# Eight additional in-projection products ahead of each token tile's sixteen

**Profiler page.** How to read it: one execution, slowest core, us unless ns; L and a number is a source line. 1 busy time by engine, 2 the same in 40 slices (tenths; PEclk the granted TensorE clock), 3 DMA queues, 4 the chain that set the end, 5 groups by cost and what they waited for, 6 DMA issues and landing times.

```text
span 2046.6 us, 28351 instructions; the slowest of 8 cores (2035.8 to 2046.6 us)
## 1 busy us (share of the span) xinstructions
PE 1965.9 (96%) x9244; PEld 954.7 (47%) x9358; DVE 1359.7 (66%) x1500; ACT 1095.1 (54%) x1165; POOL 469.6 (23%) x445
## 2 busy tenths in 40 slices
PE   3778999999999999999999999999999999999998
PEld 3766444444444444444444444444444444444443
DVE  6998323224787785565663655589888876788784
ACT  3987766564444446667775646664434432344341
POOL 0003001000233333242420685282011111011101
PEclk8887789999999999999999999999999999999999
DMA  9999979995899997999997898995466758767561
GB/s 311 338 340 333 309 251 299 331 318 177 275 298 306 294 305 219 290 296 301 302 308 262 284 330 279 323 295 169 154 236 219 239 179 273 263 209 248 177 215 62
DMA packets 154445, 543.27 MB, mean 265 GB/s; under 512 B 21564, under 2 KB 66620, under 8 KB 118364
## 3 DMA queue, kind: packets, MB, share of 16 engines
q1 hardware_dynamic: 56540, 371.93, 55.5%
q0 software_dynamic: 29152, 85.63, 13.7%
q10 hardware_dynamic: 68608, 83.91, 12.0%
HBM read 445.83 MB, written 95.55 MB: 265 GB/s over the span
## 4 chain that ended last, share of the span: by engine, by line
PE 91%; DVE 3%; DMA 2%; issue 1%; ACT 1%; DVEq 1%; SPq 0%; POOLq 0%; ACTq 0%
PE ps L893 60%; PE ps L965 26%; PE ps L1029 3%; DMA stg<-w1B 1%; PE ps L815 1%; PE ps L840 1%; DVE at L1067 1%; DMA wq<-w3B 1%; DVE at L1052 1%; DVE at L1075 1%; DVE at L1061 0%; DVEq L1053 0%; PE ps L827 0%; ACT qx L1475 0%; ACT stg L1482 0%
## 5 line engine op out<-in xcount | busy, mean ns | idle before, releaser
L893 PE MATMUL ps<-qx,wq 128*128 128x512 bf16 x5518 | 1231.8, 384 | 8.4 <-DVE at L1349 1.7
L893 PEld LDWEIGHTS ps<-qx,wq 128*128 128x128 fp8e4 x5632 | 555.9, 99 | 683.4 <-issue 71.4
L1486 ACT ACTIVATE stg<-stg,th 128x2048 int16<-128x2048 f32 x131 | 259.8, 1994 | 65.8 <-DMA stg<-w2B 32.1
L1482 ACT ACTIVATE stg<-stg 128x2048 f32<-128x2048 f32 x117 | 223.0, 1911 | 56.0 <-DMA stg<-w2B 34.9
L1616 ACT ACTIVATE at<-at,th 128x512 f32<-128x512 f32 x176 | 126.1, 717 | 228.6 <-DVE at L1334 226.1
L1334 DVE TENSOR_TENSOR at<-ps,at 128x512 f32<-128x512 f32 x128 | 88.1, 689 | 229.2 <-PE ps L893 183.7
L965 PE MATMUL ps<-at,qx 128*128 128x512 fp8e4 x1056 | 235.8, 379 | 0.1
L1195 DVE TENSOR_TENSOR stg<-stg,ev 128x1536 int16<-128x1536 f32 (+1 forms) x120 | 191.7, 1622 | 36.7 <-DMA stg<-h_scr 35.6
L1349 DVE TENSOR_TENSOR at<-ps,at 128x512 f32<-128x512 f32 x176 | 120.9, 687 | 125.0 <-PE ps L893 117.8
L1318 DVE TENSOR_TENSOR ps<-ps,ha 128x512 f32<-128x512 f32 x172 | 120.4, 700 | 124.7 <-ACT ha L1517 112.4
L1517 ACT ACTIVATE ha<-at 128x512 f32<-128x512 f32 x176 | 109.4, 622 | 171.7 <-DVE at L1349 160.0
(11 more groups left out here) (177 smaller groups left out, 1982.8 us busy)
## 6 DMA issues: line engine op xcount, KB each, us to landing
stg<-w2B SPq DMA_DIRECT2D x88, 1024.0 KB, 12.4
stg<-w1B SPq DMA_DIRECT2D x83, 1024.0 KB, 13.6
stg<-w3B SPq DMA_DIRECT2D x81, 1024.0 KB, 10.6
stg<-h_scr SPq DMA_DIRECT2D x60, 768.0 KB, 6.0
h_scr<-at ACTq DMA_DIRECT2D x176, 256.0 KB, 9.7
stg<-h_scr SPq DMA_DIRECT2D x60, 640.0 KB, 5.9
at<-bc_scr POOLq DMA_DIRECT2D x64, 384.0 KB, 10.7
a_scr<-at ACTq DMA_DIRECT2D x72, 256.0 KB, 16.3
```

Source lines behind the costliest of these rows:

```text
L893: return pe.matmul(bank(u)[:], wq_s((m, hb))[:, j:j + 128], qx[:, o:o + 512], start=(c == 0), stop=(c == NCC - 1))
L1482: sc.activation(stg_s(p), stg_s(p), AF.Abs, accum_out=mcol(p)).then_inc(s_pc, 1)
L1486: sc.activation(stgi(p), stg_s(p), AF.Copy, scale=wscale(PIECES[p][1])).then_inc(s_pc, 1)
```

**Starting point.**

- three runs, us: 2036.33, 2043.92, 2145.73
- median, us: 2043.92
- profiled execution, us: 2048.17
- its spans by core, us: 2035.8 to 2046.6 (core 4 the slowest)
- its mean granted TensorE clock, cores 0 to 7: 0.970 to 0.975
- TensorE matmul busy, core 4: 1965.9 us (96%)
- VectorE / ScalarE busy, core 4: 1359.7 us (66%) / 1095.1 us (54%)
- in-projection (L815): 16 tiles x 16 products, shown as 512 matmul records
- x and w loads: DMA share, 50 to 150 us: 1.00
- TensorE / VectorE / ScalarE busy, 75 to 100 us: 17.8 / 23.5 / 21.9 us

**Reference program.**

```python
xn = _layernorm(x, axis=-1)
# branch s: recurrent
h = layer_norm(xn, ln_w, ln_b) @ in_proj_W.T          # (L, 2048) @ (2048, 96)
h = silu(conv3(h) + conv_b)
y = ssm(h, ...)                                       # selective scan, 16 states
s = y @ out_proj_W.T + xn
# branch g: feed-forward
wq = clip(round(w / mean(|w|)), -1, 1)                # w1, w3: 5632 x 2048; w2: 2048 x 5632
aq = round(a * 127 / max|a|)                          # per token
g = silu(bitlinear(silu(bitlinear(xn, w1)) * bitlinear(xn, w3), w2))
out = x + s * g
```

**Change tried.** In front of the sixteen products of a tile, `in_proj` issues eight more: the same weights and data as the first eight, into the same PSUM quarter, each with start and stop set. The first of the sixteen has start set and overwrites the result. Nothing waits for the eight and they signal nothing. They stand behind the waits for the folded weights, for the bank and for the tile's copies.

```diff
             if t % 4 == 0 and g >= 2:
                 pe.wait_ge(s_ipe, g - 1)
             pe.wait_ge(s_zev, 4 * t + 4)
+            for c in range(8):
+                pe.matmul(ps[6 + g % 2][0:D, o:o + 128], inproj_sb[:, c * D:(c + 1) * D],
+                          zT(t)[:, c, :], start=True, stop=True)
             for c in range(NCC):
                 ins = pe.matmul(ps[6 + g % 2][0:D, o:o + 128],
                                 inproj_sb[:, c * D:(c + 1) * D], zT(t)[:, c, :],
```

**Effect.** Run time went up by 0.61%.

| | before | with the change |
|---|---|---|
| median of six executions, us | 2042.49 | 2054.89 |
| lowest, us | 2036.33 | 2052.27 |
| ratio | | 1.0061, interval 1.0033 to 1.0089 |
| profiled execution, us | 2048.17 | 2053.13 |
| its cores 0 to 7, us | 2041.5, 2038.0, 2040.1, 2041.6, 2046.6, 2043.0, 2035.8, 2039.1 | 2051.6, 2046.9, 2031.9, 2025.5, 2033.7, 2025.1, 2031.4, 2025.9 |

The kernel became 0.6% slower, while six of its eight cores became faster in the profiled execution. (Executions in which one die ran some per cent slower than the other, in one case of the kernel before with all its four cores at a mean granted clock of 0.81, are left out of every ratio.)

The account below looks back on a forecast made before the run. The prologue was taken as bound by VectorE up to about 150 us and by TensorE from about 155 us. Delay and give-back summed to +13 - 15 = -2 us, giving 2042 us, range 2030 to 2059.

Parts of the forecast that it names:

- the prologue's delay: In the prologue: extra products on TensorE's chain and in some middle tiles end it 11 to 15 us later.
- the give-back: Low-clock stretch: busier TensorE in the prologue brings it 30 to 60 us earlier, returning 8 to 18 us on the slowest core.
- Its own price: Feed-forward products after 205 us: the stretch costs 0.19 x 115 = 22 us on core 4, 0.19 x 70 = 13 on core 6.
- The forecast's way to the slower side: Stretch stays, or begins earlier and lasts as long; the whole delay of 13 us and more remains, about 2058 us.

**Why the prediction was wrong.**

**The main cause.** The change costs what it adds behind about 128 us, less the idle time that TensorE had there, and on a core that keeps its stretch at the lower clock almost all of that stays to the end. (Each core of the kernel before has one such stretch, about 160 us at a granted clock of 0.81, which reaches from the prologue into the feed-forward products.) On core 0, the slowest of the changed kernel, eight in-projections lie behind that point, 8 x 2.13 = 17 us of extra products at a granted clock of 0.81; TensorE had idled 5.3 us between 127 and 185 us and with the change did not idle there at all; the first feed-forward product moved from 202.5 to 213.5 us, by 11.0, and the core's end by 10.1 us. From there on TensorE is nearly full to the end (1835 of 1850 us from 200 us on), so the delay stays. Another 1.3 us came off because the transposes at 150 us no longer ran at the half clock behind an idle time (3.60 us before, 2.27 with the change); the tile at 123 us started 0.8 us later. With the extra products of tiles 0 to 7 alone the kernel did not become slower (ratio 0.9990, interval 0.9961 to 1.0019, the first feed-forward product at 202.4 to 205.0 us); with those of tiles 8 to 15 alone that product came at 211.2 to 213.4 us, the median core 7.5 us later, against 9.0 us for the whole change in another session. With the stretch, the products of the last three tiles were not run alone, so how the 9 us split between them (3 x 2.13 = 6.4 us) and the tiles ahead of them is worked out and not shown.

**The size of the prologue's delay** was forecast as 11 to 15 us, with 13 in the sum. It was 11.0 us on core 0, and 8 to 11 us when both kernels ran side by side. This term was right in mechanism and a little large.

**The step that failed is the give-back.** The forecast said that a busier TensorE brings the stretch at 0.81 on 30 to 60 us earlier, out of the feed-forward products, and puts 15 us against the 13. Its own price, 0.19 us for each us of the stretch, gives 6 to 11 us for such a move and not the 8 to 18 that it books, so with 13 us of delay even the move itself would have left the kernel 2 to 7 us slower. The move did not come. On core 0 the stretch was settled at 131 us before and at 132 us after, and over at 291 and 293 us: nothing came back. In a second pair of profiles the kernel before had the stretch from 80 to 106 us on, depending on the core, and the changed kernel from 131 to 132 us on all eight cores: later, not earlier. The stretch was taken to follow load. The traces show no such thing: from 50 to 115 us TensorE's busy time on core 0 rose from 50.9 to 59.4 us of 65, with no earlier onset. If the slowest core of each profile is compared, core 4 before and core 0 after, some of the delay did come back: the first feed-forward product is 8.7 us later (204.8 to 213.5) and the end 5.0 us (2046.6 to 2051.6), where the stretch ended at 293 us and not at 320. These two executions do not stand for the rule: the median of the kernel rose by 12 us.

**What was read wrongly** is one execution taken for the rule. In the profile before, the stretch began between 127 and 160 us, and the slowest core was one of the two with the latest (over at 321 us), so an earlier one looked like the gain to be had. In the other profiled execution of the same kernel it began at 80 to 106 us. A place that varies this much from one execution to the next is no term for a sum.

**What did come back, came back where it does not count.** On six cores of the first profile of the change the stretch was missing altogether; core 3 started its feed-forward products 2.4 us late and ended 16.1 us early (2041.6 to 2025.5). The metric is the slowest core, and in each execution of the change that the ratio rests on at least cores 0 and 1 had the stretch, to go by their mean clock (granted clock 0.974 to 0.978 against 0.987 to 0.991). The forecast's way to the slower side, the stretch stays and the whole delay remains, about 2058 us, is what happened, at 2055.

**The clock sets the price.** In a session in which 0.81 came only in short pulses, the products of tiles 8 to 15 alone moved the first feed-forward product by about 6 us, and those of the last three tiles alone by as much: 3 x 1.85 = 5.5 us, and the ones ahead of them found idle time (TensorE idled 10 us from 130 to 185 us with the last three tiles' products alone, and 0.2 us with those of tiles 8 to 15). The first kernel was 0.15% slower (interval 0.05 to 0.25%), the second 0.11%, which is not clear of noise. The full change itself was not run in such a session, but on the six cores of its first profile that had no stretch the first feed-forward product came only 2.2 to 4.4 us later than on the same cores before, which had the stretch. Doubled to sixteen extra products, the change made the kernel 1.45% slower even in the session without the stretch, because TensorE then needs 10.9 us for a tile in the mean against VectorE's 9.5 to 10.2 and is the bound of nearly every tile.

**What stays open** is what starts the stretch, why six cores of one profile of the change lacked it, and why it came in some sessions only. In 48 of the 50 stretches in seven profiles, the core had come back from the half clock (1.2 of 2.4 GHz) one to eight microseconds earlier; the two others, in the changed kernel with 20 more products ahead of tile 7, entered it within a microsecond of their neighbours without having been at the half clock since 54 us. Returns without a stretch behind them are more frequent still. All ten stretches of the full change's two profiles followed the return at 124 to 128 us; on seven of those ten cores TensorE had not fallen to the half clock between 55 and 118 us, where every core of the kernel before had in both of its profiles. So a busier TensorE may well put the onset later and not earlier, but no run shows that it does: with extra products ahead of tiles 0 to 7 alone the stretch began at 54 us on two cores, 101 us on two and 131 to 133 us on four. The Trainium skill, "TensorE: Matmul & The Clock Gate", section "Part 1: The HAM clock gate (the "warmup" mystery)", describes a peak-current limiter at 13/16 of the clock that takes a whole die once a third core on it starts dense matmuls and holds while the load lasts. The level agrees with the 0.81 of these traces, and that cores enter together agrees in part. The rest does not, in the profiled executions: there the two pairs of cores of one die entered up to 77 us apart (54 and 131 us), or one of them not at all, and the stretch ended after about 160 us while TensorE stayed full for another 1750 us at a granted clock of 1.00. For these executions the measurement decides.

**What to carry to other kernels.**

Price added work by the part of the kernel in which it lands: ahead of a point where another engine is the bound it can be free, behind it every product is on the path less the idle time that the timeline still shows; and price it at the clock that is granted there. Do not book a gain on a low-clock stretch moving: look first, in several executions or on all cores, whether its place is a property of the kernel at all. When the metric is the slowest core, a gain that some cores get and others do not is worth nothing.

**What the runs showed of the hardware.**

The granted clock of 0.81 came in two forms on the same chip: in one session, in four variants of the change, as pulses of 3 to 17 us in the prologue and none in the feed-forward products (kernel before 2031.9 to 2041.5 us), in a later one, in another variant, as a single long stretch (kernel before 2049.9 to 2060.1 us). The long form lasts about 160 us on most cores (132 to 293 us, 102 to 263 us, 82 to 243 us), 150 to 195 us on all, and is shared by the cores 0 and 1, 2 and 3, 4 and 5, 6 and 7, which mostly enter it within a few microseconds of each other and leave it together. A matmul of 512 columns takes 437 ns in it and 379 outside, and 40 us hold 154 of them instead of 187.
